# Eleven slots instead of nine for normalised tiles, five tiles ahead of each group, and the last tiles before the late weight loads

## The chip, the cores and the metric

The kernel runs on all 8 cores of one Trainium2 chip. Each core takes one of the eight batch entries, with no exchange between cores. The time is that of the slowest core, in microseconds of device time. The engines of a core are TensorE (PE in the profile), VectorE (DVE), ScalarE (ACT), GpSimd (POOL) and SyncE (SP, which here only issues DMAs).

## What is computed

Per core, x is 4096 tokens of 1024 channels.

```
h  = layernorm(x)                      # no gain, no bias
q, k, v = h @ W_qkv.T                  # 16 heads of 64
q, k = exp(-q*q/2), exp(-k*k/2)
kv = k^T v per head;  z = 1 / (q . sum_n(k) + 1e-6)
x  = x + (q kv z) @ W_proj.T + b_proj
h2 = layernorm(x)
x  = x + quant(h2) @ quant(W_ffn).T + b_ffn   # blocks of 32, FP6 grid, scale max/7.5
```

## The kernel before

The 4096 tokens are 32 tiles of 128 tokens (`NT`). The program has two halves.

**First half, over groups of tiles.** `STARTS = (0, 4, 10, 16, 22, 27, 32)` cuts the tiles into six groups, 0 to 5 (four, six, six, six, five and five tiles). For each tile VectorE takes mean and variance (`stats1`, lines 630 to 633), ScalarE makes 1/sqrt (`rstd1`, lines 826 and 828), and VectorE writes the normalised tile in bf16 into a ring of SBUF slots (`norm1`, line 640). `ln_step(n)` is `norm1(n)` and then `stats1(n + 2)`. From tile 4 on, SyncE issues a DMA transpose of the slot into `lnT` (line 306).

TensorE then does, per group, a **k phase** and a **g phase**. The k phase is 16 matmuls per tile (`k_unit`, line 394, on `lnT` and `wa`); ScalarE turns them into exp(-k*k/2) in slots behind the ring (`kts`, lines 839 and 844), and GpSimd sums these over tokens (line 962, `k_accumulate`). The g phase is 16 sums (`g_unit`, line 406), each over all tiles of the group, of ring slot times `kts`; VectorE adds each to `gt` (`g_evict`, line 656). There are six PSUM banks for both kinds, taken in turn, so that a unit waits for the eviction of the unit six before it. k-matmuls of a tile wait for its transpose (`ltr`), and the first g unit of a half waits for that half's exps of all the group's tiles.

The ring slot of tile n is `n % LNS`. `norm1(n)` with n at or above LNS waits until the g phase of the group that tile n - LNS belongs to is over.

VectorE also quantises the FFN weight, one eighth at a time (`quant_w(j)`, j from 0 to 7, lines 664 to 672), two eighths in each of groups 1 to 4. SyncE loads the eighths (`wf_load`, line 293) and transposes them into `wd_sb` (`wd_transpose`, line 297) from the same queue as the tiles' transposes.

GpSimd issues the loads of three other weights, which turn f32 into bf16 on the way: `wq` after `k_accumulate(25)` and after the eighth `wd_transpose` has landed (line 975, it takes the buffer of the FFN eighths); `wp` (line 980), into `xa`, when all 32 tiles are normalised; `wv` when the last k phase is over. `wq` is needed by the g phase of group 5.

**Second half, over tiles**: q, the merged product of kv and W_proj, the residual, the second layernorm, its quantisation and the FFN product, for every tile. Nothing in it is changed but which ring slots its temporaries take (`qtm`, `qT`, `xdT`, and the two bias rows).

The order on every engine is written out by hand in the five engine programs; each engine does its list in order.

Of the kernel before, what the change touches and what calls it, by code (L numbers as in the profile page):

```python
# [7 lines left out]
F32 = mybir.dt.float32  # L8
# [9 lines left out]
NT = NTOK // 128  # L18
FIRST = 4
STARTS = (0, 4, 10, 16, 22, 27, NT)  # L20
NG = len(STARTS) - 1
LNS = 9
KS = 6


def build_nc():
# [47 lines left out]
    def slot(i, n=1):  # L74
        return ring[:, i * D:(i + n) * D]

    bp_bc, bf_bc = slot(0, 2).bitcast(F32), slot(2, 2).bitcast(F32)
    wpv = xa[:].bitcast(BF16)
    kvT = ksr[:]
    qk = kacc[:]  # L80
# [87 lines left out]
    def lns(n):  # L168
        return slot(n % LNS)

# [12 lines left out]
    def kts(n):  # L183
        return slot(LNS + n - STARTS[group_of(n)])

# [12 lines left out]
        return wq[:, (4 + j % 2) * D:(5 + j % 2) * D]  # L198

    def qtm(n):  # L200
        return slot(5 + n % 4)

    def qT(n):
        return slot((14, 15, 16, 9)[n % 4])

    def xdT(n):
        return slot(10 + n % 3)

    def l2s(n):
        return xa[:, (n % 2) * D:(n % 2 + 1) * D]  # L210
# [72 lines left out]
    def sync_program(e):  # L283
        def load1(n):
            e.dma_start(out=xs1(n), in_=x_d[128 * n:128 * (n + 1), :]).then_inc(xld[n % 4], 16)

        def load2(n):
            e.dma_start(out=xs2(n), in_=x_d[128 * n:128 * (n + 1), :]).then_inc(x2l[n % 8], 16)

        def wf_load(j):  # L290
            if j >= 2:
                e.wait_ge(wfq, j - 1)
            e.dma_start(out=l2w(j), in_=wf_d[128 * j:128 * (j + 1), :]).then_inc(wf_s[j % 2], 16)

        def wd_transpose(j):
            e.wait_ge(wfq, j + 1)
            e.dma_start_transpose(
                out=wd[:].rearrange("p (c o) -> p c o", c=8)[:, :, 128 * j:128 * (j + 1)],
                in_=xdw(j)).then_inc(wtr[j % 2], 16)

        load1(0)
        e.wait_ge(wk_s[3], 16)
        for n in range(NT):
            e.wait_ge(nrm, n + 1)
            if n >= FIRST:
                e.dma_start_transpose(out=chunks(lnt(n)), in_=lns(n)).then_inc(ltr[n % 4], 16)  # L306
            if n + 4 < NT:
                load1(n + 4)
            if n == 4:
                wf_load(0)  # L310
                wf_load(1)
            for g in range(1, 5):
                if n == (STARTS[g] + 4 if g > 1 else STARTS[2]):
                    wd_transpose(2 * g - 2)
                    if g < 4:
                        wf_load(2 * g)
                if n == STARTS[g + 1]:
                    wd_transpose(2 * g - 1)
                    if g < 4:
                        wf_load(2 * g + 1)  # L320

        def store(n):
            e.dma_start(out=out_d[128 * n:128 * (n + 1), :], in_=xs2(n)).then_inc(sto[n % 8], 16)

        def q_transpose(n):
            if n >= 4:
                e.wait_ge(mmm, 2 * (n - 3))
            e.wait_ge(qzd, n + 1)
            e.dma_start_transpose(out=chunks(qT(n)), in_=qtm(n)).then_inc(qtr[n % 4], 16)


        e.wait_ge(gev, g_count(NG - 1, 1, 1))
        load2(0)
        q_transpose(0)
        e.wait_ge(gev, g_count(NG - 1, 1, 3))
        load2(1)
        e.wait_ge(gev, g_count(NG - 1, 1, 5))
        load2(2)
        e.wait_ge(gmm, 16 * NG)
        e.dma_start(out=bp_bc, in_=bp_d.unsqueeze(0).broadcast_to([128, D])).then_inc(bia, 16)  # L340
        q_transpose(1)
        e.dma_start(out=bf_bc, in_=bf_d.unsqueeze(0).broadcast_to([128, D])).then_inc(bia, 16)
        e.wait_ge(gev, 16 * NG)
        load2(3)
        q_transpose(2)
        e.wait_ge(kvm, 2)
        for n in range(4, 8):
            load2(n)

        for n in range(1, NT + 3):  # L350
            if n <= NT - 2:
                if n >= 4:
                    e.wait_ge(fmm, 2 * (n - 3))
                e.wait_ge(xq, n)
                e.dma_start_transpose(out=chunks(xdT(n - 1)),
                                      in_=xds(n - 1)).then_inc(xtr[(n - 1) % 3], 16)
            if n + 2 < NT:
                q_transpose(n + 2)
            if 2 <= n < NT - 4:
                e.wait_ge(rs2, n - 1)  # L360
                store(n - 2)
            if n >= 3 and n + 5 < NT:
                e.wait_ge(sto[(n - 3) % 8], 16 * ((n - 3) // 8 + 1))
                load2(n + 5)

        for n in range(NT - 6, NT - 3):
            e.wait_ge(rsp, n - NT + 7)
            store(n)
        for n in range(NT - 3, NT - 1):
            e.wait_ge(rs2, n - 2)  # L370
            store(n)
        for h in range(2):
            e.wait_ge(rs2, NT - 3 + h)
            e.dma_start(out=out_d[128 * (NT - 1):128 * NT, 512 * h:512 * (h + 1)],
                        in_=xs2(NT - 1)[:, 512 * h:512 * (h + 1)]).then_inc(sto[7], 16)
        for s in range(8):
            e.wait_ge(sto[s], 16 * (NT // 8) + (16 if s == 7 else 0))
# [237 lines left out]
    def vector_program(e):  # L615
# [19 lines left out]
        def norm1(n):  # L635
            q = n % 4
            e.wait_ge(rst, n + 1)
            if n >= LNS:
                e.wait_ge(gmm, 16 * (group_of(n - LNS) + 1))
            e.tensor_scalar(lns(n), xs1(n), mv[:, 2 * q:2 * q + 1], rstd[:, q:q + 1],  # L640
                            ALU.subtract, ALU.mult).then_inc(nrm, 1)

        def ln_step(n):
            norm1(n)
            if n + 2 < NT:
                stats1(n + 2)
# [28 lines left out]
        def quant_w(j):  # L675
            e.wait_ge(wf_s[j % 2], 16 * (j // 2 + 1))
            if j >= 2:
                e.wait_ge(wtr[j % 2], 16 * (j // 2))
            quant(l2w(j), xdw(j), wfq, small[:])
# [13 lines left out]
        ln_step(4)  # L693
        for c in range(8):
            g_evict(0, 1, c)
            if c == 1:
                ln_step(5)
            if c == 5:
                ln_step(6)
        for g in range(1, NG):  # L700
            s, end = STARTS[g], STARTS[g + 1]
            for n in range(s + 3, end):
                ln_step(n)
                if 1 < g < NG - 1 and n == s + 3:
                    quant_w(2 * g - 2)
            if g == 1:
                quant_w(0)
            if g == NG - 1:
                break
            quant_w(2 * g - 1)  # L710
            for h in range(2):
                for c in range(8):
                    g_evict(g, h, c)
                    if 8 * h + c in (3, 7, 11):
                        ln_step(end + (8 * h + c) // 4)

        den = tr[:, 192:256].bitcast(F32)

# [73 lines left out]
        n = NT - 1  # L792
# [29 lines left out]
    def scalar_program(e):  # L822
        def rstd1(n):
            q = n % 4
            e.wait_ge(st1, n + 1)
            e.activation(lv[:, q:q + 1], mv[:, 2 * q + 1:2 * q + 2], AF.Ln, bias=eps5[:])  # L826
            e.drain()
            e.activation(rstd[:, q:q + 1], lv[:, q:q + 1], AF.Exp, scale=-0.5).then_inc(rst, 1)
# [61 lines left out]
        rstd1(6)  # L890
        rstd1(7)
        rstd1(8)
        for g in range(1, NG):
            s, end = STARTS[g], STARTS[g + 1]
            for n in range(s, end):
                k_half(0, n)
                k_half(1, n)
                if n == s and n + 5 < NT:
                    rstd1(n + 5)
                if s + 2 <= n < end - 2 and n + 4 < NT:  # L900
                    rstd1(n + 4)
            if g < NG - 1:
                for n in range(end + 2, min(end + 5, NT)):
                    rstd1(n)

        def merge_evict(c):
            e.wait_ge(mcm, c + 1)
# [38 lines left out]
    def gpsimd_program(e):  # L946
# [17 lines left out]
        for n in range(NT):  # L964
            if n == NT - 1:

                e.wait_ge(kmm, 2 * NT)
                for h in range(2):
                    e.dma_start(out=wa[:, 4096 * h:4096 * (h + 1)], in_=wv_d[:, h, :]).then_inc(wv_s[h], 16)
            k_accumulate(n)  # L970
            if n == STARTS[NG - 1] - 2:
                e.wait_ge(wtr[0], 64)
                e.wait_ge(wtr[1], 64)
                for i in range(4):
                    e.dma_start(out=wq[:, 2048 * i:2048 * (i + 1)].rearrange("p (c o) -> p c o", c=2),
                                in_=wq_d[:, 2 * i:2 * i + 2, :]).then_inc(wq_s[i], 16)
            if n == NT - 4:
                e.wait_ge(nrm, NT)
                for i in range(4):
                    e.dma_start(out=wpv[:, 2048 * i:2048 * (i + 1)].rearrange("p (c o) -> p c o", c=2),  # L980
                                in_=wp_d[:, 2 * i:2 * i + 2, :]).then_inc(wp_s[i], 16)
# [82 lines left out]
```

## Time and profile before

| | |
|---|---|
| median of 3 runs | 638.93 us (636.66 to 638.96) |
| profiled execution | 643.52 us, its span 642.0 us |
| cores in that execution | 616.0 to 642.0 us |
| busy on the slowest core | PE 578.7, DVE 495.5, POOL 297.6, ACT 289.7 us |
| share of the chain that ended last | PE 70%, DMA 12%, DVE 6%, DVEq 4%, SPq 3% |

The span is the slowest core's, from its first to its last instruction; the execution's own time is 1.5 us longer. A row of the timeline gives start, duration, engine, line, operation, output and inputs, how many instructions it merges, and in brackets the idle time of the engine before it with what ended that.

### The profile page before, as it was taken

To read this page: it belongs to the slowest core of one execution; us is meant where nothing else is said; L and a number is where in the kernel's file an instruction comes from. 1 tells how busy PE (TensorE), PEld (TensorE's weight loads), DVE (VectorE), ACT (ScalarE), POOL (GpSimd) and SP (SyncE) were. 2 spreads that over 40 slices of the span, in tenths; PEclk is the share of its full clock that TensorE was granted. 3 is DMA by queue.
4 is the path that set the end of the run, shared out by engine and by line. 5 is a ranking of instruction groups with operands and counts; after the bars stand their busy time and mean duration, and the time that the engine had idled before them with its cause. 6 is when DMAs were issued, how large, how long until landed. Compare 5 with 4: busy or idle time off the path is not lost.

```text
span 642.0 us, 9340 instructions; the slowest of 8 cores (616.0 to 642.0 us)
## 1 busy us (share of the span) xinstructions
PE 578.7 (90%) x2704; PEld 261.6 (41%) x2704; DVE 495.5 (77%) x660; ACT 289.7 (45%) x561; POOL 297.6 (46%) x153
## 2 busy tenths in 40 slices
PE   2999996996999923799999999999999999999886
PEld 1444442442444411345444444444444444444333
DVE  5299989599598900047699999999998999999975
ACT  3447235135135121322674655646464555546452
POOL 2045314216105231202776575756656575756563
PEclk9999998999999976799999999999999999999999
DMA  8759196286193599667335565554656465555434
GB/s 201 192 129 231 30 255 130 80 196 149 20 200 93 115 133 122 30 125 185 111 117 137 145 179 132 165 150 147 165 144 180 127 172 132 164 136 161 98 82 164
DMA packets 120961, 90.26 MB, mean 141 GB/s; under 512 B 105424, under 2 KB 105424, under 8 KB 120656
## 3 DMA queue, kind: packets, MB, share of 16 engines
q1 hardware_dynamic: 118464, 79.71, 50.8%
q0 software_dynamic: 2448, 9.96, 9.2%
q8 instruction: 23, 0.38, 0.3%
q14 instruction: 26, 0.21, 0.1%
HBM read 55.57 MB, written 16.78 MB: 113 GB/s over the span
## 4 chain that ended last, share of the span: by engine, by line
PE 70%; DMA 12%; DVE 6%; DVEq 4%; SPq 3%; issue 2%; ACTq 1%; ACT 1%; POOL 0%; POOLq 0%
PE mm L455 17%; PE att L484 16%; PE ffp L499 15%; DMA lnT<-ring 8%; PE att L406 5%; PE ffp L406 4%; DVEq L632 4%; PE mm L406 3%; PE mm L394 3%; DMA wa<-wk 2%; PE ffp L394 2%; PE att L394 1%; SPq L306 1%; ACTq L840 1%; DMA ring<-xa 1%
## 5 line engine op out<-in xcount | busy, mean ns | idle before, releaser
L962 POOL TENSOR_TENSOR kacc<-kacc,ring 128x1024 f32<-128x1024 f32 x30 | 68.2, 2275 | 147.8 <-ACT ring L844 147.6
L993 POOL TENSOR_TENSOR ring<-ring,zr 128x1024 bf16<-128x1024 bf16 x32 | 60.8, 1901 | 125.8 <-DVE zr L734 125.8
L484 PE MATMUL att<-wa,ring 128*128 128x512 bf16 x512 | 115.7, 379 | 1.7 <-DVE gt L771 1.6
L455 PE MATMUL mm<-wq_sb,lnT 128*128 128x512 bf16 x512 | 116.4, 379 | 0.0
L499 PE MATMUL ffp<-wd_sb,ring 128*128 128x512 bf16 x464 | 106.6, 383 | 2.3 <-DMA ring<-xa 2.3
L985 POOL TENSOR_TENSOR gt<-gt,ring 128x1024 f32<-128x1024 f32 x32 | 75.4, 2359 | 8.7 <-DMA ring<-bffn 8.7
L989 POOL TENSOR_TENSOR gt<-gt,ring 128x1024 f32<-128x1024 f32 x32 | 75.5, 2359 | 4.1 <-ACT xa L870 4.1
L484 PEld LDWEIGHTS att<-wa,ring 128*128 128x128 bf16 x512 | 49.9, 98 | 62.6 <-issue 2.6
L455 PEld LDWEIGHTS mm<-wq_sb,lnT 128*128 128x128 bf16 x512 | 50.0, 98 | 60.2
L499 PEld LDWEIGHTS ffp<-wd_sb,ring 128*128 128x128 bf16 x464 | 45.7, 99 | 58.7 <-issue 5.4
L394 PE MATMUL mm<-wa,lnT 128*128 128x512 bf16 x192 | 47.3, 401 | 18.3 <-DMA lnT<-ring 17.8
L394 PE MATMUL ffp<-wa,lnT 128*128 128x512 bf16 x160 | 41.5, 418 | 20.4 <-DMA lnT<-ring 19.8
L858 ACT ACTIVATE nm<-rsum 128x1 f32<-128x1 f32 x32 | 6.5, 203 | 117.3 <-DVE gt L771 117.3
L771 DVE SCALAR_TENSOR_TENSOR gt<-att,gt 128x1024 f32<-128x1024 f32 x32 | 39.1, 1222 | 11.4 <-PE att L484 11.3
L406 PE MATMUL att<-ring 128*128 128x512 bf16 x198 | 46.0, 379 | 0.9 <-ACT ring L844 0.9
L826 ACT ACTIVATE lv<-mv,eps 128x1 f32<-128x1 f32 x32 | 9.3, 290 | 81.4 <-DVE mv L633 81.4
L853 ACT ACTIVATE ring<-sqb 128x512 bf16<-128x512 f32 x64 | 40.3, 630 | 8.3
L849 ACT ACTIVATE sqb<-mm 128x512 f32<-128x512 f32 x64 | 37.1, 580 | 13.2 <-PE mm L455 13.2
L730 DVE TENSOR_REDUCE tr<-kacc 128x16 f32<-128x1024 f32 x32 | 39.3, 1228 | 4.6 <-issue 0.5
L844 ACT ACTIVATE ring<-sqb 128x512 bf16<-128x512 f32 x64 | 40.3, 630 | 5.5
L726 DVE TENSOR_TENSOR kacc<-ring,kvp 128x1024 f32<-128x1024 bf16 x32 | 39.1, 1220 | 2.9
L870 ACT ACTIVATE xa<-gt,nb,rstd 128x1024 f32<-128x1024 f32 x32 | 39.7, 1241 | 2.4 <-issue 0.3
(103 smaller groups left out, 797.1 us busy)
## 6 DMA issues: line engine op xcount, KB each, us to landing
gt<-x SPq DMA_DIRECT2D x32, 512.0 KB, 4.1
out<-gt SPq DMA_DIRECT2D x31, 512.0 KB, 2.9
xa<-x SPq DMA_DIRECT2D x29, 512.0 KB, 5.3
wq_sb<-wf SPq DMA_DIRECT2D x8, 512.0 KB, 6.2
wa<-wk POOLq DMA_DIRECT2D x4, 512.0 KB, 14.1
wq_sb<-wq POOLq DMA_DIRECT2D x4, 512.0 KB, 12.2
xa<-wp POOLq DMA_DIRECT2D x4, 512.0 KB, 25.7
wa<-wv POOLq DMA_DIRECT2D x2, 1024.0 KB, 10.9
```

The source lines that it names most:

```text
L394: m = e.matmul(bank[banks[i]], lnT_tile(c, n), w_half(wa, c, h), start=(c == 0), stop=(c == 7))
L406: m = e.matmul(bank[banks[i]], lns(n)[:, 128 * c:128 * (c + 1)], kts(n)[:, 512 * h:512 * (h + 1)], start=(n == first), stop=(n == end - 1))
L455: m = e.matmul(mm[h], lnT_tile(c, n), w_cols(wq, c, 512 * h), start=(c == 0), stop=(c == 7))
L484: m = e.matmul(bank[2 + g], qT(n)[:, 128 * c:128 * (c + 1)], w_half(wa, c, g), start=(c == 0), stop=(c == 7))
L499: m = e.matmul(bank[4 + g], xdT(n)[:, 128 * c:128 * (c + 1)], w_cols(wd, c, 512 * g), start=(c == 0), stop=(c == 7))
L844: e.activation(kts(n)[:, 512 * h:512 * (h + 1)], sqs(k), AF.Exp, scale=-0.5).then_inc(kex, 1)
L853: e.activation(qtm(n)[:, 512 * h:512 * (h + 1)], sqs(u), AF.Exp, scale=-0.5).then_inc(qex, 1)
L870: e.activation(l2s(n), xs2(n), AF.Identity, bias=nb[:, q:q + 1], scale=rstd[:, q:q + 1]).then_inc(nr2, 1)
L962: e.tensor_tensor(ksr[:] if n == NT - 1 else kacc[:], kacc[:], kts(n), ALU.add).then_inc(kac, 1)
L985: e.tensor_tensor(xs2(n), xs2(n), bp_bc, ALU.add).then_inc(xb, 1)
L989: e.tensor_tensor(xs2(n), xs2(n), bf_bc, ALU.add).then_inc(xf, 1)
L993: e.tensor_tensor(heads(qtm(n)), heads(qtm(n)), zs(n).broadcast_to([128, 16, 64]), ALU.mult).then_inc(qzd, 1)
```

## The change

`LNS` goes from 9 to 11, so a tile may be normalised while the group of the tile eleven before it is done. With it the orders of VectorE, ScalarE and SyncE are written anew: at the end of a group's g phase, tiles up to five past the group's last are normalised (three before). In the k phase of groups 1 to 4 VectorE does what is left up to tile `STARTS[g] + 6`, then `quant_w`, one more `ln_step`, then the second `quant_w`. SyncE does both `wd_transpose` of a group after tile `STARTS[g] + 7` is normalised. GpSimd issues `wp` after `k_accumulate(26)` instead of after `k_accumulate(28)`; it still waits for all 32 tiles.

```
-LNS = 9
+LNS = 11
+AHEAD = 5
...
-            if n == 4:
+            if n == 7:
                 wf_load(0)
                 wf_load(1)
-            for g in range(1, 5):
-                if n == (STARTS[g] + 4 if g > 1 else STARTS[2]):
-                    wd_transpose(2 * g - 2)
-                    if g < 4:
-                        wf_load(2 * g)
-                if n == STARTS[g + 1]:
-                    wd_transpose(2 * g - 1)
-                    if g < 4:
-                        wf_load(2 * g + 1)
+            for g in range(1, NG - 1):
+                if n == STARTS[g] + AHEAD + 2:
+                    for j in range(2 * g - 2, 2 * g):
+                        wd_transpose(j)
+                        if j + 2 < 8:
+                            wf_load(j + 2)
...
-        for g in range(1, NG):
+        done = 8
+        for g in range(1, NG - 1):
             s, end = STARTS[g], STARTS[g + 1]
-            for n in range(s + 3, end):
-                ln_step(n)
-                if 1 < g < NG - 1 and n == s + 3:
-                    quant_w(2 * g - 2)
-            if g == 1:
-                quant_w(0)
-            if g == NG - 1:
-                break
+            while done < s + AHEAD + 2:
+                ln_step(done)
+                done += 1
+            quant_w(2 * g - 2)
+            ln_step(done)
+            done += 1
             quant_w(2 * g - 1)
             for h in range(2):
                 for c in range(8):
                     g_evict(g, h, c)
-                    if 8 * h + c in (3, 7, 11):
-                        ln_step(end + (8 * h + c) // 4)
+                    if 8 * h + c in (3, 7, 11) and done < min(end + AHEAD, NT):
+                        ln_step(done)
+                        done += 1
...
-            if n == NT - 4:
+            if n == STARTS[NG - 1] - 1:
                 e.wait_ge(nrm, NT)
```

Left out of it: the new slots of the second half's temporaries, ScalarE's `rstd1` calls (in the order in which the tiles are now normalised, two of them after the first tile of group 1), and the places of the three `ln_step` calls in group 0 (after evictions 1, 4 and 7).

**VectorE, k phase of group 1.** Before, the two quantisations stand behind one another, after tiles 7, 8 and 9:

```order
L664 TENSOR_REDUCE small<-wq_sb 128x32 [waits wf0_s]
L666 TENSOR_SCALAR small<-small 128x32
L668 RECIPROCAL small<-small 128x32
L670 TENSOR_TENSOR y<-wq_sb,small 128x1024
L672 TENSOR_TENSOR wq_sb<-y,small 128x1024
L664 TENSOR_REDUCE small<-wq_sb 128x32 [waits wf1_s]
```

Now tile 10 (not in these rows) is normalised ahead of them and tile 11 between them:

```order
L662 TENSOR_REDUCE small<-wq_sb 128x32 [waits wf0_s]
L664 TENSOR_SCALAR small<-small 128x32
L666 RECIPROCAL small<-small 128x32
L668 TENSOR_TENSOR y<-wq_sb,small 128x1024
L670 TENSOR_TENSOR wq_sb<-y,small 128x1024
L638 TENSOR_SCALAR ring<-xa,mv,rstd 128x1024 [waits rst,gmm]
L628 BN_STATS bn<-xa 128x6 [waits xld1]
L629 BN_STATS bn<-xa 128x6
L631 BN_AGGR mv<-bn 128x2
L662 TENSOR_REDUCE small<-wq_sb 128x32 [waits wf1_s]
```

Two `ln_step` calls more stand ahead of the first eviction of group 1.

**SyncE, the end of the first half.** `lnT<-ring` rows are the tiles' transposes. Before, four tiles come after the last transpose of FFN weight:

```order
L297 DMA_TRANSPOSE wd_sb<-wq_sb 128x8x128 [waits wfq]
L306 DMA_TRANSPOSE lnT<-ring 128x8x128 [waits nrm]
L285 DMA xa<-x 128x1024
L297 DMA_TRANSPOSE wd_sb<-wq_sb 128x8x128 [waits wfq]
L306 DMA_TRANSPOSE lnT<-ring 128x8x128 [waits nrm] x4
```

Now two tiles do:

```order
L306 DMA_TRANSPOSE lnT<-ring 128x8x128 [waits nrm]
L285 DMA xa<-x 128x1024
L306 DMA_TRANSPOSE lnT<-ring 128x8x128 [waits nrm] x2
L297 DMA_TRANSPOSE wd_sb<-wq_sb 128x8x128 [waits wfq] x2
L306 DMA_TRANSPOSE lnT<-ring 128x8x128 [waits nrm] x2
```

**GpSimd, the weight loads.** Before, three sums stand between `wq` and `wp`:

```order
L962 TENSOR_TENSOR kacc<-kacc,ring 128x1024 [waits kex,kac] x25
L975 DMA wq_sb<-wq 128x2048 [waits wtr0,wtr1]
L975 DMA wq_sb<-wq 128x2048 x3
L962 TENSOR_TENSOR kacc<-kacc,ring 128x1024 [waits kex,kac] x3
L980 DMA xa<-wp 128x2048 [waits nrm]
```

Now one does:

```order
L957 TENSOR_TENSOR kacc<-kacc,ring 128x1024 [waits kex,kac] x25
L970 DMA wq_sb<-wq 128x2048 [waits wtr0,wtr1]
L970 DMA wq_sb<-wq 128x2048 x3
L957 TENSOR_TENSOR kacc<-kacc,ring 128x1024 [waits kex,kac]
L976 DMA xa<-wp 128x2048 [waits nrm]
```

## Rows read from the trace of the kernel before

**Rows 1.** Cores of the profiled execution: span and mean granted TensorE clock.

```profile
core 3: 642.0 us, clock 0.968
...
core 6: 616.0 us, clock 0.989
```

**Rows 2.** Timeline of PE, core 3: every wait over 1 us for a transpose.

```profile
106.25 4.95 PE L394 MATMUL ffp<-wa,lnT 128*128 128x512 bf16 x16 [4.22 <-DMA lnT<-ring]
113.26 3.61 PE L394 MATMUL mm<-wa,lnT 128*128 128x512 bf16 x16 [2.06 <-DMA lnT<-ring]
...
152.74 3.61 PE L394 MATMUL att<-wa,lnT 128*128 128x512 bf16 x16 [1.33 <-DMA lnT<-ring]
159.99 5.30 PE L394 MATMUL ffp<-wa,lnT 128*128 128x512 bf16 x16 [3.64 <-DMA lnT<-ring]
...
201.33 3.61 PE L394 MATMUL mm<-wa,lnT 128*128 128x512 bf16 x16 [1.50 <-DMA lnT<-ring]
...
241.04 5.81 PE L394 MATMUL ffp<-wa,lnT 128*128 128x512 bf16 x16 [11.92 <-DMA lnT<-ring]
...
261.06 6.04 PE L394 MATMUL mm<-wa,lnT 128*128 128x512 bf16 x16 [14.21 <-DMA lnT<-ring]
```

**Rows 3.** Timeline of PE, core 6: group 1, and the wait in group 5.

```profile
65.50 3.62 PE L394 MATMUL att<-wa,lnT 128*128 128x512 bf16 x15
68.95 2.75 PE L406 MATMUL ffp<-ring 128*128 128x512 bf16 x12
...
232.58 6.02 PE L394 MATMUL ffp<-wa,lnT 128*128 128x512 bf16 x16 [4.38 <-DMA lnT<-ring]
```

**Rows 4.** Timeline of DVE, core 6, group 1: tile 8, first quantisation, first evictions.

```profile
54.55 2.70 DVE L640 TENSOR_SCALAR ring<-xa,mv,rstd 128x1024 bf16<-128x1024 f32 x1
...
61.96 1.19 DVE L664 TENSOR_REDUCE small<-wq_sb 128x32 f32<-128x1024 f32 x1
...
75.15 1.28 DVE L656 TENSOR_TENSOR gt<-ffp,gt 128x512 f32<-128x512 f32 x2
```

**Rows 5.** Timeline of DVE, core 6, group 3: tile 19, a reduction, the first eviction.

```profile
139.52 0.81 DVE L640 TENSOR_SCALAR ring<-xa,mv,rstd 128x1024 bf16<-128x1024 f32 x1
...
141.76 1.22 DVE L664 TENSOR_REDUCE small<-wq_sb 128x32 f32<-128x1024 f32 x1
...
165.94 0.69 DVE L656 TENSOR_TENSOR gt<-mm,gt 128x512 f32<-128x512 f32 x1 [3.57 <-PE mm L406]
```

**Rows 6.** Timeline, core 3: the last transpose of FFN weight, then wq, then wp.

```profile
212.77 1.22 SPq L297 DMA_TRANSPOSE wd_sb<-wq_sb  x1
...
218.89 2.23 POOL L975 DMA_DIRECT2D wq_sb<-wq  x4 [14.25 <-DMA wd_sb<-wq_sb]
...
232.79 2.17 POOL L980 DMA_DIRECT2D xa<-wp  x4
```

**Rows 7.** Line 306, core 6, the transpose issued at 214.5 us.

```profile
DMA to landing us min/median/max: 3.1/3.1/3.1
```

**Rows 8.** Line 306, core 6, the transpose issued at 219.2 us.

```profile
L306 SPq DMA_TRANSPOSE lnT<-ring x1: 1322/1322/1322, 219.2 to 219.2; - x1
...
DMA to landing us min/median/max: 13.2/13.2/13.2
```

**Rows 9.** Line 306, core 3, the last three tiles (issue ns, start us, landing us).

```profile
L306 SPq DMA_TRANSPOSE lnT<-ring x3: 2702/9465/17572, 220.0 to 234.1; - x3
...
DMA to landing us min/median/max: 20.8/29.8/36.2
```

**Rows 10.** Line 306, core 0, the last three tiles, issued from 221.9 to 235.1 us.

```profile
DMA to landing us min/median/max: 15.6/16.2/18.2
```

**Rows 11.** Line 975, core 6: the four issues of wq.

```profile
L975 POOL DMA_DIRECT2D wq_sb<-wq x4: 547/564/680, 217.0 to 218.6; - x4
...
DMA to landing us min/median/max: 5.7/9.7/13.0
```

**Rows 12.** Line 980, core 3: the four issues of wp.

```profile
DMA to landing us min/median/max: 22.6/25.7/29.0
```

More of the change, by code:

```diff
@@ L21 @@
 NG = len(STARTS) - 1
-LNS = 9
-KS = 6
+LNS = 11
+AHEAD = 5
 def build_nc():
@@ L75, in slot @@
         return ring[:, i * D:(i + n) * D]
-    bp_bc, bf_bc = slot(0, 2).bitcast(F32), slot(2, 2).bitcast(F32)
+    bp_bc, bf_bc = slot(5, 2).bitcast(F32), slot(7, 2).bitcast(F32)
     wpv = xa[:].bitcast(BF16)
@@ L200, in qtm @@
     def qtm(n):
-        return slot(5 + n % 4)
+        return slot(n % 4)
     def qT(n):
-        return slot((14, 15, 16, 9)[n % 4])
+        return slot((4, 10, 16, 13)[n % 4])
     def xdT(n):
-        return slot(10 + n % 3)
+        return slot((9, 11, 12)[n % 3])
     def l2s(n):
@@ L695, in vector_program @@
             g_evict(0, 1, c)
[L696 to L699, printed above, removed]
-        for g in range(1, NG):
-            s, end = STARTS[g], STARTS[g + 1]
-            for n in range(s + 3, end):
-                ln_step(n)
-                if 1 < g < NG - 1 and n == s + 3:
-                    quant_w(2 * g - 2)
-            if g == 1:
-                quant_w(0)
-            if g == NG - 1:
-                break
+            if c in (1, 4, 7):
+                ln_step(5 + c // 3)
+        done = 8
+        for g in range(1, NG - 1):
+            s, end = STARTS[g], STARTS[g + 1]
+            while done < s + AHEAD + 2:
[4 more added lines that the diff above has]
+            done += 1
             quant_w(2 * g - 1)
@@ L892, in scalar_program @@
         rstd1(8)
+        done = 9
         for g in range(1, NG):
@@ L897, in scalar_program @@
                 k_half(1, n)
[L898 to L904, printed above, removed]
+                late = end + AHEAD + 2 if n == end - 1 else s + AHEAD + (2, 3, 4)[min(n - s, 2)]
+                while done < min(late, NT):
+                    rstd1(done)
+                    done += 1
         def merge_evict(c):
```

## Prediction

> **What bounds the kernel now.** I read the cores first. They span 616.0 to 642.0 us though all do the same work [rows 1], so something costs one core 26 us more than another. The page's busy shares come next: TensorE 90% of the span, VectorE 77%. The chain that ended last is TensorE for 70%, and DMA for 12%, most of that transposes of normalised tiles. In the second half TensorE has no idle time to speak of and the change leaves its order alone, so whatever the change is worth lies in the first half.
>
> The timeline of TensorE on the slowest core gives every wait for a transpose [rows 2]. Sixteen matmuls of a tile take 3.61 us by their row, and more (4.95 to 6.04 us) right behind a long wait, because the granted clock is low there; that excess belongs to the wait. By group:
>
> - group 2: 4.22 + 2.06 + (4.95 - 3.61) = 7.6 us
> - group 3: 1.33 + 3.64 + (5.30 - 3.61) = 6.7 us
> - group 4: 1.5 us
> - group 5: 11.92 + 14.21 + (5.81 - 3.61) + (6.04 - 3.61) = 30.8 us
>
> Together 46.5 us. On core 6 the last group loses only 4.38 + (6.02 - 3.61) = 6.8 us [rows 3]. The difference of 24 us to core 3 is nearly the whole difference of their spans. So the kernel's time is set by the core that fares worst in group 5.
>
> The waits have two causes. In groups 2 and 3 three tiles are ready when the k phase begins, which is 3 x 3.45 us of work (a tile's matmuls follow each other every 68.95 - 65.50 us [rows 3]), while VectorE has a quantisation to do between the fourth tile and the fifth. In group 5 all tiles are normalised in time, but the transposes are in flight together with `wq` and then `wp`. A transpose issued before these loads lands after 3.1 us [rows 7]. One issued 2.2 us after the first `wq` issue lands after 13.2 us, at 232.4, when `wq` itself ends (218.6 + 13.0 = 231.6) [rows 8, 11]. On core 3 the last three need 20.8 to 36.2 us, and `wp` was issued at 232.8 while they were still under way [rows 6, 9].
>
> **The change, part by part.** The sum is made against the profiled execution's span of 642.0 us.
>
> *Groups 2 to 5, the waits.* Five tiles are ready at the start of a k phase, 17.3 us of matmuls, and the sixth is VectorE's first work in that phase. These waits go if VectorE keeps up. From tile 19's normalisation to the end of group 3's second quantisation it needs 165.94 - 3.57 - 139.52 = 22.9 us for three `ln_step` and two `quant_w` [rows 5], and that is what it has after the change too. The g phase's work is 16 evictions of 0.64 us (two take 1.28 [rows 4]) and three `ln_step` of 2.24 us (141.76 - 139.52 [rows 5]), 17 us. That makes 39.9 us in a group in which TensorE has 2 x 6 x 3.45 = 41.4 us of work: VectorE keeps up, with under 2 us to spare. Without waits the span is 642.0 - 46.5 = 595.5 us.
>
> *Group 1 pays.* Two `ln_step` (tiles 10 and 11) now stand before its first eviction. The low price is 2 x 2.24 us [rows 5]; the high one is what the two for tiles 8 and 9 took in this very phase, 61.96 - 54.55 = 7.4 us, GpSimd's sums running beside them [rows 4]. Before, VectorE came to the first eviction at 75.15 without idle time [rows 4]. After, that is 79.6 to 82.6, and the bank is free 0.7 us later. TensorE wants that bank for its seventh g unit, three pairs of 2.75 us after 68.95, at 77.2 [rows 3]. Before, this was just in time; now it waits 3.1 to 6.1 us, and nothing behind gives it back. I take 6, since the rows of the same phase are the nearer. ScalarE's order has the same fault: it waits for the statistics of tiles 10 and 11 between the exps of tiles 4 and 6. That delays the first g unit, but inside the same wait, so I add nothing.
>
> *Group 4 pays a little.* It has five tiles. VectorE enters its k phase some 1.4 us after TensorE (the last unit's eviction), needs 22.9 us, and has the first eviction done at 25.0. TensorE wants that bank at 17.3 + 6 x 1.15 = 24.2: +0.8 us (0 to 3). In the groups of six it wants it at 20.7 + 8.3 = 29, so they pay nothing.
>
> *Tiles 30 and 31 against `wq` and `wp`.* Count from the start of group 4's k phase. The second quantisation ends at 24.3. The transpose of that eighth is issued then; on core 3 `wq` followed such an issue by 218.89 - 212.77 = 6.1 us [rows 6], so `wq` goes out at 30.4. Tile 30 is normalised four evictions and 0.8 us after the quantisation, at 27.7: its transpose is 2.7 us ahead of `wq` and lands as in [rows 7]. Tile 31 comes four evictions later, at 31.0, just behind the first issue of `wq`. That is the place where one transpose stood before, and it landed 15.4 us after the first `wq` issue on core 6 [rows 8, 11] and 21.9 us after it on core 3 (220.0 + 20.8 - 218.9) [rows 6, 9]. TensorE reaches tile 31 at 17.3 + 17.3 + 0.8 + 4 x 3.45 = 49.2, which is 18.8 us after `wq`. So no wait on a core like 6, and 3.1 us with up to 2.4 us of low clock on one like 3. I take +1, range 0 to 5.5. The loads themselves are hidden: `wq` is wanted 3.4 us later still, and took 14.6 us from first issue to last landing [rows 11].
>
> *The rest at nothing.* The weight eighths are loaded later but still a group ahead of their use. On GpSimd `k_accumulate(26)` is queued behind `wq`, as before; ScalarE wants it at the start of group 5, some 2 us after it is done, and six banks cover it. `qtm`, `qT`, `xdT` and the bias rows go to slots that are free by group 5. If one were not, its wait would stand at the seam between the halves, and cost at most the 4 us or so between two g pairs.
>
> Sum: 595.5 + 6 + 0.8 + 1 = 603.3 us span, and 1.5 us outside it, 604.8: **605 us**. The profiled execution was 643.5, against a median of 638.9. I do not scale the sum down by that, since the whole spread between executions is likely the wait in group 5, which is no part of what remains.
>
> **Rivals.**
>
> *Tile 31 lands with `wp`.* `wp` is now issued about 4.5 us after `wq` (2.2 us of issues and one sum) instead of 13.9 [rows 6], so there is no gap in that stream. For it: transposes in flight under both loads took 29.8 and 36.2 us [rows 9], and on core 6 the transpose ended only when the load ended [rows 8, 11]. Against it: on core 0 the last three, two of them partly under `wp`, took 15.6 to 18.2 us [rows 10]. Price: two loads of 14.6 us and 0.8, landing 30 us after `wq`, a wait of 11.2 us and 2.4 of low clock. 605 - 1 + 13.6 = 618 us. The Trainium skill, "DMA: Bandwidth & Descriptors", section on queues, rings and completion order, has a rule that leans this way: a DMA engine goes round-robin between the queues that have work, a packet from each. By it a transpose is neither first nor last but shares every turn with the load, for as long as there is one; the trace agrees in that the transpose of [rows 8] was slowed fourfold and yet landed.
>
> *VectorE becomes the bound.* Its spare time is under 2 us a group, and it works closer behind GpSimd's sums. If each of groups 2 to 4 costs it 2 to 3 us more than there is, 605 + 6 = 611 us.
>
> *Group 1 pays less.* At the low price of an `ln_step`, and with group 4 and tile 31 free, 595.5 + 3.1 + 1.5 = 600 us.
>
> *The change does not do it.* If tiles 13, 14, 19 and 20 still come late, by the ring's wait or the x loads, groups 2 and 3 keep their 14.3 us: 619 us.
>
> *Slower.* If tiles 30 and 31 are both caught, one after the other, at core 3's prices (36.2 and then 29.8 us [rows 9]), tile 31 lands 36.2 + 29.8 - 2.7 = 63 us after `wq`, 44.5 us late: 605 - 1 + 44.5 + 2.4 = 651 us. It decides from a landing 54 us after `wq`. Even `wq` and `wp` at core 3's pace end after 234.4 + 29.0 - 218.9 = 44.5 us [rows 6, 12], which would be 632 us, so this needs more than that core showed.
>
> **How the numbers follow.** The sum 0.55, with its own range of 602 to 610; tile 31 with `wp` 0.24; VectorE 0.08; group 1 less 0.09; no effect in groups 2 and 3 0.02; slower 0.02. The range of 598 to 619 holds these but for the last and the tails of the second. A change of 0.5%, some 3 us, is about what a measurement of this kernel can tell from none. All cases but one are far beyond it: faster 0.97, same 0.01, slower 0.02.
>
> **What the profile after would show.** Right: all eight spans within some 6 us of each other, instead of 26; no wait for `lnT<-ring` over 1 us in groups 2 to 4; a wait of TensorE of 3 to 6 us in the middle of group 1's g phase, ended by VectorE; tile 31's transpose landing 15 to 22 us after the first `wq` issue. Wrong: one wait for a transpose of 10 us or more in group 5, ending with `wp`; idle time of TensorE before g units in groups 2 and 3, ended by VectorE. The forecast rests most on tile 31, and on the 2 us that VectorE has to spare.

## The result, and the profile after

The changed kernel takes 0.966 of the time before, 95% interval 0.959 to 0.973, with the kernel before at 637.79 us median (four runs) on the same chip. The ratio stands on its executions of 614.12, 615.42 and 616.34 us; in three others (640.53, 641.7 and 642.0 us) cores of one die show a lower clock, so the plain median of four runs, 627.97 us, says little. The profiled execution is the one of 615.42 us. The forecast was 605 us, and the first rival's 618 us. The measured time lies in the stated range of 598 to 619 us, but outside the 602 to 610 us of the prediction's own sum, and nearer to the rival. Why is the subject of what follows.

First the longest and the shortest span of the eight cores, which answer to [rows 1].

```profile
core 4: 613.9 us, clock 0.986
core 5: 607.3 us, clock 0.992
```

All eight lie within 6.6 us of each other; before it was 26 us. Then two parts of the page of the slowest core: the busy shares, and the chain that ended last by engine.

```profile
PE 572.2 (93%) x2651; PEld 260.8 (42%) x2704; DVE 492.3 (80%) x660; ACT 289.6 (47%) x561; POOL 297.7 (48%) x153
PE 79%; DMA 9%; DVE 4%; DVEq 3%; issue 2%; SPq 1%; ACT 1%; ACTq 1%; POOL 0%; POOLq 0%
```

TensorE has gone from 90% to 93% of the span and from 70% to 79% of the chain. Now TensorE's timeline on core 4, the slowest: every wait of over 1 us between 60 and 240 us. It answers to [rows 2].

```profile
66.86 5.30 PE L392 MATMUL mm<-wa,lnT 128*128 128x512 bf16 x16 [4.42 <-DMA lnT<-ring]
84.57 2.75 PE L404 MATMUL ffp<-ring 128*128 128x512 bf16 x11 [1.18 <-DVE gt L654]
235.91 6.26 PE L392 MATMUL att<-wa,lnT 128*128 128x512 bf16 x16 [7.00 <-DMA lnT<-ring]
```

Groups 2 to 4 have no row: their waits in [rows 2] are gone, on all eight cores. The low clock shows in the granted clock: over the 6.26 us of the last row it is 0.57 of full speed, so mostly the lower of TensorE's two levels (1.2 of 2.4 GHz). What is left is group 1 (4.42 us and 5.30 - 3.61 = 1.69 us of low clock for a transpose, then 1.18 us for VectorE, 7.3 us in all) and tile 31 (7.00 us and 6.26 - 3.61 = 2.65 us of low clock, 9.65 us). Every core has the wait for tile 31, of 4.9 to 7.6 us.

The transposes of tiles 30 and 31 and the loads of `wq` and `wp` on that core show why. Each row gives the issues of a line and the time from issue to landing.

```profile
L306 SPq DMA_TRANSPOSE lnT<-ring x1: 1233/1233/1233, 204.4 to 204.4; - x1
DMA to landing us min/median/max: 5.7/5.7/5.7
...
L970 POOL DMA_DIRECT2D wq_sb<-wq x4: 547/562/572, 204.9 to 206.5; - x4
DMA to landing us min/median/max: 7.5/12.6/17.2
...
L306 SPq DMA_TRANSPOSE lnT<-ring x1: 1492/1492/1492, 209.8 to 209.8; - x1
DMA to landing us min/median/max: 25.8/25.8/25.8
...
L976 POOL DMA_DIRECT2D xa<-wp x4: 547/564/572, 210.3 to 211.9; - x4
DMA to landing us min/median/max: 16.3/20.2/23.5
```

Tile 30, issued 0.5 us ahead of `wq`, lands after 5.7 us, at 210.1. Tile 31, issued 4.9 us behind the first issue of `wq` and 0.5 us ahead of `wp`, lands at 209.8 + 25.8 = 235.6. `wq` is in at 206.5 + 17.2 = 223.7, and that did not free it; `wp` is in at 211.9 + 23.5 = 235.4, and that did. TensorE had come to tile 31 at 228.9.

Last, VectorE in group 1 on core 4, which answers to [rows 4].

```profile
62.48 0.70 DVE L628 BATCH_NORM_STATS2 bn<-xa 128x6 f32<-128x512 f32 x1 [2.86 <-DMA xa<-x]
...
68.00 0.69 DVE L628 BATCH_NORM_STATS2 bn<-xa 128x6 f32<-128x512 f32 x1 [3.16 <-DMA xa<-x]
...
73.88 2.62 DVE L638 TENSOR_SCALAR ring<-xa,mv,rstd 128x1024 bf16<-128x1024 f32 x1
...
83.74 1.28 DVE L654 TENSOR_TENSOR gt<-ffp,gt 128x512 f32<-128x512 f32 x2
```

The first eviction stands at 83.74 us. In the kernel before it stood at 75.56 us on this core (75.15 on core 6 [rows 4]). Besides the two `ln_step` that the prediction counted, two waits for `x` tiles stand in it.

### The profile page after: what moved, and what is told of

It is laid out like the page before. It is cut to its first block, busy times and chain, and to the rows that moved or that the text cites. A ratio compares the mean times of both kernels' runs of the same rounds, so it can differ in the third digit from the quotient of the medians.

```text
span 613.9 us, 9285 instructions; the slowest of 8 cores (607.3 to 613.9 us)
## 1 busy us (share of the span) xinstructions
PE 572.2 (93%) x2651; PEld 260.8 (42%) x2704; DVE 492.3 (80%) x660; ACT 289.6 (47%) x561; POOL 297.7 (48%) x153
## 4 chain that ended last, share of the span: by engine, by line
PE 79%; DMA 9%; DVE 4%; DVEq 3%; issue 2%; SPq 1%; ACT 1%; ACTq 1%; POOL 0%; POOLq 0%
PE mm L453 18%; PE att L482 17%; PE ffp L497 15%; PE att L404 6%; PE ffp L404 5%; DMA lnT<-ring 4%; PE mm L392 4%; PE att L392 4%; PE mm L404 4%; PE ffp L392 3%; DMA wa<-wk 2%; DMA xa<-x 2%; DVEq L630 2%; DMA ring<-xa 1%; SPq L306 1%
## 5 line engine op out<-in xcount | busy, mean ns | idle before, releaser
L392 PE MATMUL mm<-wa,lnT 128*128 128x512 bf16 x186 | 46.5, 400 | 6.2 <-DMA lnT<-ring 4.4
L392 PE MATMUL att<-wa,lnT 128*128 128x512 bf16 x158 | 39.0, 399 | 7.6 <-DMA lnT<-ring 7.0
L404 PE MATMUL ffp<-ring 128*128 128x512 bf16 x170 | 39.8, 379 | 1.4 <-DVE gt L654 1.2
```

The costliest lines, as they stand in the source:

```text
L392: m = e.matmul(bank[banks[i]], lnT_tile(c, n), w_half(wa, c, h), start=(c == 0), stop=(c == 7))
L404: m = e.matmul(bank[banks[i]], lns(n)[:, 128 * c:128 * (c + 1)], kts(n)[:, 512 * h:512 * (h + 1)], start=(n == first), stop=(n == end - 1))
```

## The experiments

Three readings of the wait at tile 31 were open: the transpose is held by the whole stream `wq` and `wp`; `wq` alone slows it enough; or it is late by itself. For group 1 there were two: the late `x` tiles and transposes, or VectorE's list of work. All ratios are against the kernel before, run on the same chip.

**wp late.** `wp` is issued after `k_accumulate(28)`, as in the kernel before; the rest is the changed kernel.

```
-            if n == STARTS[NG - 1] - 1:
+            if n == NT - 4:
                 e.wait_ge(nrm, NT)
                 for i in range(4):      # wp
```

> The changed kernel, with wp issued where it was before (after k_accumulate(28)). Theory A, the stream: tile 31's transpose shares the DMA engines with the weight stream and lands when that stream has a gap; with wq alone in flight it lands about 1 us after wq's last landing, 17 to 19 us after wq's first issue, and TensorE, which reaches tile 31 some 24 us after that issue, does not wait. The wait of 5 to 7 us and 2.6 us of low clock in group 5 go: about 9 us off, 606 us. Theory B, the place alone: the transpose is late because it is issued behind wq, wherever wp stands; it still lands about 26 us after its issue, and the time stays at 615 us. Theory C: wp comes late for the merged product instead, a wait of 5 us or more before line 469, 612 us or more.

605.92 us, ratio 0.956 (0.952 to 0.960), spans of 597.2 to 604.3 us. The wait at tile 31 is gone on all eight cores. On core 5 the transpose of tile 31, the issues of `wq`, and TensorE at tile 31:

```profile
L306 SPq DMA_TRANSPOSE lnT<-ring x1: 1605/1605/1605, 210.6 to 210.6; - x1
DMA to landing us min/median/max: 13.5/13.5/13.5
...
L970 POOL DMA_DIRECT2D wq_sb<-wq x4: 547/562/573, 205.7 to 207.3; - x4
DMA to landing us min/median/max: 7.7/12.2/16.0
...
229.54 3.62 PE L392 MATMUL att<-wa,lnT 128*128 128x512 bf16 x16
```

It lands at 224.1 us, 0.8 us after `wq` is in (207.3 + 16.0 = 223.3), and 5.4 us before it is wanted. The span is 9.6 us shorter than the changed kernel's, which is the 9.65 us read there. So `wq` alone holds the transpose too, but not long enough to cost anything, and `wp` right behind it was the whole loss.

**Half of wp.** Two of the four pieces of `wp` right behind `wq`, two after `k_accumulate(28)`.

```
-                for i in range(4):
+                for i in range(2):      # the other two under n == NT - 4
```

> The changed kernel, with two of the four wp loads left after k_accumulate(26) and two after k_accumulate(28). If tile 31's transpose lands when the stream of weight loads queued with it ends, it now lands between the two cases seen: some 18 us after wq's first issue with wq alone in flight, 30 to 31 us with all of wp behind it, so about 24 to 25 us here, with the end of the second wp load. TensorE reaches tile 31 24 us after that issue, so the wait shrinks to 0 to 1.5 us and the time to 606 to 608 us. If instead it is wp's issue as such (GpSimd's writing of descriptors, or that another load stands behind) that costs, the transpose still lands 30 us after and the time stays at 615.

607.04 us, ratio 0.958 (0.956 to 0.961). On core 1, the transpose of tile 31, the two early pieces of `wp`, and TensorE at tile 31:

```profile
L306 SPq DMA_TRANSPOSE lnT<-ring x1: 1697/1697/1697, 211.1 to 211.1; - x1
DMA to landing us min/median/max: 19.7/19.7/19.7
...
L976 POOL DMA_DIRECT2D xa<-wp x2: 547/560/572, 211.6 to 212.2; - x2
DMA to landing us min/median/max: 15.8/16.9/18.0
...
231.16 3.61 PE L392 MATMUL att<-wa,lnT 128*128 128x512 bf16 x16 [0.92 <-ACT sqb L836]
```

Counted from the first `wq` issue, tile 31 lands after 18.4 us with `wq` alone, after 24.6 us with half of `wp`, and after 30.7 us with all of it. Each time that is within 1 us of the landing of the last piece queued with it (here 212.2 + 18.0 = 230.2, against 230.8). TensorE loses the part that passes its own arrival: little here. On this core it sat idle for 0.92 us, which the profile puts down to ScalarE, and on core 5 for 1.28 us, put down to the transpose.

**wq after the last tile.** One wait puts `wq` behind the normalisation of tile 31; `wp` stays right behind `wq`.

```
                 e.wait_ge(wtr[1], 64)
+                e.wait_ge(nrm, NT)
                 for i in range(4):      # wq
```

> The changed kernel with one wait more: GpSimd issues wq only when all 32 tiles are normalised, so some 5 us later, at the moment at which SyncE issues tile 31's transpose; wp still follows 4.4 us behind. Both loads are in flight together with the transpose, as in the changed kernel; only the order at the front differs. If what is issued ahead of the stream, or level with it, goes through (tile 30's transpose, issued 0.5 us ahead of wq, landed after 5.7 us), tile 31 lands after 5 to 8 us, its wait goes, and the time is 605 to 607 us, unless wq now comes late: it would land about 227 us, 5 us before it is wanted. If the transpose has to share every turn with the stream for as long as there is one, it still lands with wp, now 5 us later, and the time is 618 to 620 us.

606.27 us, ratio 0.957 (0.952 to 0.961). On core 2, the transpose of tile 31, then `wq` and `wp`:

```profile
L306 SPq DMA_TRANSPOSE lnT<-ring x1: 1232/1232/1232, 207.9 to 207.9; - x1
DMA to landing us min/median/max: 6.6/6.6/6.6
...
L971 POOL DMA_DIRECT2D wq_sb<-wq x4: 547/562/572, 208.4 to 210.0; - x4
DMA to landing us min/median/max: 8.3/12.8/17.0
...
L977 POOL DMA_DIRECT2D xa<-wp x4: 545/558/575, 212.6 to 214.2; - x4
DMA to landing us min/median/max: 17.4/21.1/24.8
```

The stream is as dense as in the changed kernel, and its last piece lands at 239.0 us, later than there. Yet the transpose, now 0.5 us ahead of its first issue, takes 6.6 us instead of 25.8. So what costs is not that a load is in flight, but being queued behind its head.

The packets on the DMA queues show why. The transposes go through one queue (`hardware_dynamic`), the weight loads through another (`software_dynamic`); a row gives packets, MB, and the time of the packets as a share of the engines. First the changed kernel, core 4, from 216 to 232 us, with tile 31's transpose in flight. Then this run, core 2, from 207.9 to 211.0 us: the loads' queue has no row, as none of their packets had started.

```profile
q0 software_dynamic: 708, 2.58, 95.5%
q1 hardware_dynamic: 708, 0.18, 14.1%
...
q1 hardware_dynamic: 1024, 0.26, 44.3%
```

The two queues take turns, packet for packet, but a packet of a load carries 2.58 / 708 = 3.6 KB and one of a transpose 0.25 KB. A transpose is 1056 packets; the eight pieces of `wq` and `wp` are 1152. Between issue and landing of tile 31 in the changed kernel, 1056 packets of it went by and 1078 of the loads. It had used up nearly as many turns as the stream had left when the stream ended. With `wq` alone 506 packets of the load went by, and most of the transpose's followed in the 3 us around the load's end. Here 1024 of the 1056 had gone before the first packet of the load. On all cores of the changed kernel, of the one with half of `wp` and of the one below with `wp` early, the two counts agree within 2% from 6 us behind the issue to 3.5 us ahead of the landing.

**The kernel before, with wp early.** The same move made in the old order: `wp` after `k_accumulate(26)` instead of after `k_accumulate(28)`.

```
-            if n == NT - 4:
+            if n == STARTS[NG - 1] - 1:
                 e.wait_ge(nrm, NT)      # wp
```

> The kernel before, with wp issued after k_accumulate(26) (and all 32 normalisations, as before). There tiles 29, 30 and 31 are transposed behind wq's issue. Theory A, the stream: on every core tile 29 to 31 then land only with wp, 31 us or more after wq's first issue, where TensorE wants tile 29 some 10 us after it. Each core loses in group 5 what core 3 lost before (about 31 us), and the cores no longer differ by 26 us but by under 12: 636 to 646 us. Rival: the three transposes get their turns between two loads as well as beside one, only the last is held: about 5 us more than a good core of before, 622 to 632 us.

637.35 us, ratio 1.005 (1.003 to 1.008). The spans are 627.7 to 635.7 us, 8 us apart instead of 26. Every core now has one wait of 16.5 to 20.1 us in group 5; before, seven cores waited 4.1 to 14.2 us there and core 3 waited 26.1 us. On core 0, TensorE in group 5 and the transpose of tile 29 that it waits for:

```profile
253.00 5.53 PE L394 MATMUL ffp<-wa,lnT 128*128 128x512 bf16 x16 [19.24 <-DMA lnT<-ring]
...
L306 SPq DMA_TRANSPOSE lnT<-ring x1: 1818/1818/1818, 224.6 to 224.6; - x1
DMA to landing us min/median/max: 28.1/28.1/28.1
```

It lands at 252.7 us; `wp` is in at 252.5. The loss is 21 us, less than the 31 us expected from [rows 2], as two late tiles come in together and are paid for once (they landed at 252.7 and 253.5 us), and the third followed at 254.4 us, before it was wanted.

**Ring alone.** The kernel before with 11 slots and the moved names, and no other line of the change.

```
-LNS = 9
+LNS = 11
```

> The kernel before, with the ring of 11 slots and the new slots of the temporaries, and its old order on every engine. If room in the ring alone were what let tiles come earlier, groups 2 and 3 would lose less than 7.6 and 6.7 us. I expect nothing: VectorE's list still normalises three tiles ahead, and its normalisations did not wait for a g phase. 638 us, within 0.5% of before, with the same waits in groups 2 and 3 and the same spread between cores.

633.22 us, ratio 0.999 (0.995 to 1.003). The fastest and the slowest of its eight cores:

```profile
core 0: 632.1 us, clock 0.975
...
core 2: 616.5 us, clock 0.985
```

Two more slots by themselves do nothing. The gain needs the new orders, that is, the work that is done ahead.

**wf early.** The two loads of FFN weight are issued at tile 4 instead of 7, out of the way of the `x` tiles and of tile 8's transpose.

```
-            if n == 7:
+            if n == 4:
                 wf_load(0)
```

> The changed kernel, with the first two loads of FFN weight issued after tile 4, as before, instead of after tile 7. Theory D, the loads: these two loads stand beside the x loads of tiles 12 and 13 and the transpose of tile 8, and make all of them late; moved back, the transpose of tile 8 lands after 3 to 5 us instead of 8.5, the wait of 4.4 us for it goes, and VectorE's two waits of 3 us for x go. As GpSimd then runs beside more of VectorE's work, I expect 2 to 4 us off, 612 us. Theory E, VectorE's order: the two ln_step calls ahead of the evictions set the end of group 1 anyway, and the wait only moves behind the first g units: within 1 us of 615.

615.3 us, ratio 0.970 (0.965 to 0.975), not to be told from the changed kernel's 0.966. On core 6, TensorE's waits in group 1, and VectorE's first eviction:

```profile
53.58 3.61 PE L392 MATMUL mm<-wa,lnT 128*128 128x512 bf16 x16 [1.68 <-DMA lnT<-ring]
...
74.27 1.67 PE L404 MATMUL ffp<-ring 128*128 128x512 bf16 x7 [2.02 <-ACT ring L841]
...
84.01 4.44 PE L404 MATMUL ffp<-ring 128*128 128x512 bf16 x12 [2.89 <-DVE gt L654]
...
83.17 1.28 DVE L654 TENSOR_TENSOR gt<-ffp,gt 128x512 f32<-128x512 f32 x2
```

The wait for tile 8's transpose is gone on all eight cores (the 1.68 us here are for tile 5's, up to 3.21 us on core 4). But the eviction stands at 83.17 us, where the changed kernel had it at 83.59 us on this core, and the time comes back as waits for ScalarE and VectorE. This speaks for VectorE's list as what sets the price of group 1, with the late transposes deciding only under which name it is paid.

**Both, twice.** `wp` late and `wf` early together.

> Both edits. The two places are 150 us apart and nothing links them, so their gains should add up: 603 to 604 us if theories A and D hold, 606 if A and E hold, 615 if B and E hold.

605.52 us, ratio 0.955 (0.949 to 0.960).

> The kernel with both edits once more, on the same chip and beside the same runs of before as the lean group 1: 605 us, to compare that one with. By theory E it is 3 to 5 us slower than the lean one.

605.27 us, ratio 0.955 (0.953 to 0.957). Neither can be told from the kernel with `wp` late alone (605.92 us): `wf` early adds nothing that shows.

**A leaner group 1.** On top of both edits, one `ln_step` of group 1 is taken out from ahead of its first eviction and done behind the sixteenth; ScalarE's order follows.

```
-            while done < s + AHEAD + 2:
+            while done < s + AHEAD + (1 if g == 1 else 2):
...
-                    if 8 * h + c in (3, 7, 11) and done < min(end + AHEAD, NT):
+                    if 8 * h + c in (3, 7, 11, 15) and done < min(end + AHEAD, NT):
```

> The kernel with both edits (wp late, FFN weight loads early), and in group 1 alone VectorE normalises only tiles 8 and 9 ahead of the first quantisation and tile 10 between the two; tiles 11 to 14 follow evictions 3, 7, 11 and 15, with ScalarE's list to match. Theory E, VectorE's list: the first eviction of group 1 comes one ln_step and most of a 3 us wait for x earlier, so TensorE's waits in group 1 (0.7 to 2 us for the last exp, 2.2 to 2.9 us for the eviction, and 1.7 us of low clock behind it) shrink to under 1.5 us: 3 to 5 us off, 600 to 602 us. Rival: what is left in group 1 is the start of the kernel and the x loads, and the time stays within 1 us of the kernel with both edits.

603.04 us, ratio 0.951 (0.949 to 0.953), the best of all. The second of the two above was run beside it: the lean kernel gains 2.2 us or 0.4% on that, less than the 3 to 5 us expected. The intervals of the two ratios just touch, but its five times (601.15 to 603.91 us) all lie below those of the other (604.58 to 606.17 us). On core 3, VectorE's first eviction and TensorE's only wait over 0.5 us in group 1's g phase:

```profile
78.40 1.28 DVE L654 TENSOR_TENSOR gt<-ffp,gt 128x512 f32<-128x512 f32 x2
...
79.23 2.75 PE L404 MATMUL ffp<-ring 128*128 128x512 bf16 x12 [0.53 <-DVE gt L654]
```

The same core had the eviction at 81.43 us and a wait of 2.63 us with both edits alone. The slowest core of this kernel, core 6, lies 3.4 us above the next, and has a wait in group 1 of another kind:

```profile
55.13 5.30 PE L392 MATMUL mm<-wa,lnT 128*128 128x512 bf16 x16 [2.61 <-DMA lnT<-ring]
```

**The same, wf at tile 5.** To take that wait away, the `wf` loads move back by one tile.

```
-            if n == 4:
+            if n == 5:
```

> The lean group 1, with the first two loads of FFN weight after tile 5 instead of tile 4. With them after tile 4, tile 5's transpose landed after 7.8 us and cost some cores 2.6 us and 1.7 us of low clock; with them after tile 7, tile 8's was late. After tile 5 they would meet tile 6's, whose matmuls start 3.5 us later than tile 5's. I expect 0 to 2 us off the lean kernel's 603; the rival is that the lateness only moves on to the next transpose or x load, and the time stays.

603.47 us, ratio 0.952 (0.948 to 0.956): no difference. The rival came true: TensorE now waits for the next tile's transpose, that of tile 6, by 0.75 to 3.30 us on every core.

## Where the prediction was right, and where it missed

**The waits removed, 46.5 us: right.** Groups 2 to 4 show none on any core, and with 595.5 us left, 7.3 us for group 1 and 9.65 us for tile 31, the sum is 612.5 us; the span is 613.9. That the spread of the cores in group 5 would go with them was right too (26 us to 6.6 us). Why core 3 fared so much worse than core 0 in the kernel before, with both loads issued in much the same order and distance ([rows 9], [rows 10]), was not settled. VectorE keeps up: the rival that made it the bound falls, since no g unit of groups 2 to 4 waits for it by more than 0.3 us on any core of the changed kernel.

**Group 1 pays 6: right in size, in part by another way.** It pays 5.1 us (core 5) to 7.6 us (core 0), and 7.3 us on core 4, the slowest. The prediction placed all of it at the seventh g unit. In the trace of core 4 most of it stands at tile 8's transpose, which was issued at 58.2 us, just behind the two `wf` loads, and took 8.5 us. With these loads early, the wait moved to where the prediction had it (2.89 us and 4.44 - 2.75 = 1.69 us of low clock), and with a shorter list it shrank, by some 2 us of the time. So VectorE's list is a large part of that price; how much of the rest belongs to the start of the kernel and the `x` loads was not separated. The prediction had no term for the waits for `x` inside that list (2.86 and 3.16 us), hence 83.74 us at the first eviction where it had 79.6 to 82.6.

**Group 4 pays 0.8: it pays nothing.** The k phase begins at 180.4 us, and VectorE ends the second quantisation 20.8 us into it, not 24.3.

**Tile 31 against `wq` and `wp`, +1: this is the step that failed.** It cost 9.65 us on the slowest core, where the sum had 1, and makes 8.65 of the 10.6 us between the 603.3 us of the sum and the 613.9 us measured. Two things were taken wrongly. First the pattern: the prediction carried over that the one transpose behind `wq` landed 15.4 to 21.9 us after it, as if the place behind `wq` set the time. In that kernel `wp` came some 14 us after `wq`. The runs show that the length of the stream sets it: 18.4, 24.6 and 30.7 us for four, six and eight pieces, as the transpose gets one small packet through for each big one. Taking `wp` away from behind `wq` gives the 9.6 us back, and the time is then 605.9 us. Second the place: VectorE was 3.5 us sooner, and `wq` followed the last FFN transpose by 204.9 - 201.3 = 3.6 us instead of 6.1, so `wq` went out 24.5 us into group 4 instead of 30.4, and tile 31 came 4.9 us behind it instead of 0.6. That TensorE came to tile 31 24.0 us after `wq` rather than 18.8 was luck: with the forecast's 18.8 the wait for the same landing would have been some 5 us longer (an estimate from these two figures).

**The first rival named the mechanism** that came true, with 0.24 of the chance. It gave a landing 30 us after `wq` (30.7 measured) and a loss of 13.6 us (9.65), the difference being TensorE's later arrival. That is also why the sign set for being wrong, a wait of 10 us or more that ends with `wp`, came only in part: the wait was 7.00 us, and it ended with `wp`. The rival's picture, a transpose that shares every turn with the load, is what the packet counts of the experiments show. The range of 598 to 619 us holds the measured time because it made room for this rival. What spoke for it was there to be read: the transpose of [rows 8] ended only when `wq` did. What the prediction set against it was core 0's last three [rows 10], "two of them partly under `wp`". These rows of the kernel before, core 0, show how `wq` and `wp` stood to them:

```profile
L975 POOL DMA_DIRECT2D wq_sb<-wq x4: 547/560/815, 220.0 to 221.9; - x4
DMA to landing us min/median/max: 6.8/12.2/15.5
...
L980 POOL DMA_DIRECT2D xa<-wp x4: 547/562/572, 234.6 to 236.2; - x4
```

`wq` was in at 221.9 + 15.5 = 237.4. The transpose issued at 221.9 us landed 0.7 us later, after 16.2 us, and the one issued at 226.4 landed at 242.0, after 15.6. Only the third, issued at 235.1 and so behind the head of `wp`, took 18.2 us. `wp` had come 14.6 us behind `wq`, and so between the two the stream had a gap. The queues on core 0 from 236.5 to 238.2 us:

```profile
q1 hardware_dynamic: 1358, 0.34, 123.0%
q0 software_dynamic: 6, 0.00, 1.3%
```

These 1358 are more than one transpose's 1056: in that gap the first transpose finished and the second got most of its packets through. Behind a `wp` that comes 5.4 us after `wq`, as in the changed kernel, there is no gap. So those rows were no evidence against the rival, and should have been read apart, each against both loads.

## What to carry to other kernels

Look at what a small transfer is queued behind, how long that stream runs without a gap, and how many packets each side needs, not at how fast the transfer is alone or how few bytes it has: here a transpose issued half a microsecond ahead of eight big pieces took 6 us, and one issued five microseconds behind their head took 26. Two bulk loads with a gap between them cost a transpose behind the first less than the same two back to back, so moving work that is "hidden anyway" closer together needs the same check as moving work that is not. And a deeper ring pays only through the work done ahead in it; where the first group has to do that work on top of its own, expect it to pay some of the gain back.

## What the runs showed of the hardware

A transpose issued behind the head of a weight load landed when the load had, 0.2 to 0.8 us after its last piece: so in the changed kernel, in the ones with `wp` late, with half of it and with `wp` early in the old order, and for the one behind `wq` on seven of the eight cores before (on core 3 it was 4.4 us). A second load joins the stream and is waited for too when it is issued soon: 5.4 us after the first in the changed kernel, 7.8 us in the old order with `wp` early (230.4 against 222.6 us). Issued 14.6 us after it, on core 0 before, it left a gap and was not waited for by the transpose behind `wq`. Where between the two the change lies was not tried.

What makes it so are equal turns of unequal packets: 708 and 708 in 16 us, of 0.25 and 3.6 KB. The Trainium skill, "DMA: Bandwidth & Descriptors", section on queues, rings and completion order, has each DMA engine take a packet in turn from every queue that has work; the trace agrees, by these counts. One part of the delay lies ahead of the turns. Tile 31's transpose, issued inside the load, had no packet under way for its first 4.0 us (162 packets of the load went by), where with no load in flight (tile 30 in the run with `wq` after the last tile) the first packet came 1.1 to 1.2 us after the issue. Why that is so stays open.

VectorE's normalising step takes 0.81 us alone and up to 2.72 us beside a GpSimd sum. The timeline of core 4 shows one case on each engine:

```profile
192.65 2.61 DVE L638 TENSOR_SCALAR ring<-xa,mv,rstd 128x1024 bf16<-128x1024 f32 x1
...
192.52 2.19 POOL L957 TENSOR_TENSOR kacc<-kacc,ring 128x1024 f32<-128x1024 f32 x1 [0.88 <-ACT ring L841]
```

GpSimd's sum ends at 194.71 us, VectorE's step at 195.26, 0.55 us later. That is no accident of this row: in all 67 steps of the eight cores that were still under way when a sum ended, the step ended 0.55 or 0.56 us after it, whether it took 0.87 us in all or 2.72 us. A step that is merely slowed would not do that; these were held until the sum was over. The Trainium skill, "Trainium Architecture — The Big Picture", section "What this means for kernel authors", calls the port that the two engines share an exclusive lock and no split of bandwidth; these rows agree. The statistics (0.68 us) and the reduction (1.19 to 1.22 us) took the same beside a sum as without. No run here moved the sums, so that the steps would be faster without them was not tried.
